# Set-up loads reordered, the first norm's gain and shift folded into the qkv weights, and the activation tables loaded by one-element steps

**Profiler page.** One profiled execution on the slowest core, in us unless ns is written; L12 is line 12 of the kernel. 1 busy time (PEld: TensorE's weight loads), 2 busy tenths in 40 slices (PEclk: granted clock), 3 DMA queues, 4 the chain that ended last, 5 costly groups with the idle time before them and its releaser, 6 DMA issues.

```text
span 832.5 us, 17428 instructions
## 1 busy us (share of the span) xinstructions
PE 666.6 (80%) x6941; PEld 492.2 (59%) x6941; DVE 503.3 (60%) x1225; ACT 339.5 (41%) x773; POOL 132.5 (16%) x243
## 2 busy tenths in 40 slices
PE   3459983777999787888999787888998799884697
PEld 2237852455776556755776556755786478553386
DVE  1534356656544598776544598776544888753666
ACT  0142333275532335455532435455543343453431
POOL 5300115000102233000102133000112130002000
PEclk9759975689998899999998899999998799998799
DMA  7560005000001400000000000000000000000000
GB/s 144 128 109 1 2 1 103 2 1 3 2 2 32 72 2 1 11 5 3 2 2 1 1 2 1 11 6 2 2 2 2 0 1 11 6 2 2 1 2 13
DMA packets 23932, 14.36 MB, mean 17 GB/s; under 512 B 14510, under 2 KB 23726, under 8 KB 23854
## 3 DMA queue, kind: packets, MB, share of 16 engines
q1 hardware_dynamic: 23246, 12.72, 8.0%
q10 hardware_dynamic: 608, 0.55, 0.3%
HBM read 12.18 MB, written 1.09 MB: 16 GB/s over the span
## 4 chain that ended last, share of the span: by engine, by line
PE 54%; DVE 22%; ACT 13%; issue 6%; DMA 1%; POOL 1%; SPq 1%; POOLq 0%; ACTq 0%; DVEq 0%
PE bank L733 8%; PE bank L877 7%; ACT pt L1017 6%; PE bank L822 5%; DVE hid L1541 4%; PE bank L601 4%; PE bank L803 3%; PE bank L715 3%; PE bank L762 3%; PE bank L859 3%; PE bank L721 2%; PE bank L860 2%; DVE gsum L1531 2%; PE bank L716 2%; PE bank L691 2%
## 5 line engine op out<-in xcount | busy, mean ns | idle before, releaser
L1371 DVE TENSOR_REDUCE pmax<-bank 128x1 f32<-128x512 f32 (+14 forms) x252 | 133.7, 541 | 100.2 <-PE bank L765 56.5
L1017 ACT ACTIVATE pt<-bank 128x512 f32<-128x512 f32 (+5 forms) x308 | 136.4, 484 | 113.3 <-PE bank L721 33.9
L859 PE MATMUL bank<-ht_m,wt_hi 128*128 128x384 bf16 (+3 forms) x264 | 89.8, 347 | 33.4 <-DVE hid L1541 32.7
L877 PE MATMUL bank<-w2s,hid 128*128 128x128 f32 (+4 forms) x792 | 106.5, 277 | 0.4 <-DVE hid L1541 0.4
L877 PEld LDWEIGHTS bank<-w2s,hid 128*128 128x128 f32 (+2 forms) x792 | 100.4, 188 | 6.5 <-issue 1.5
L1050 ACT ACTIVATE silu<-bank 128x384 f32<-128x384 f32 (+2 forms) x132 | 59.5, 464 | 101.3 <-PE bank L860 100.4
L733 PE MATMUL bank<-v,pt 128*128 128x65 f32 (+3 forms) x648 | 88.8, 281 | 5.7 <-ACT pt L1017 5.7
L860 PE MATMUL bank<-ht_m,wt_lo 128*128 128x384 bf16 (+3 forms) x264 | 88.8, 343 | 0.0
L733 PEld LDWEIGHTS bank<-v,pt 128*128 128x128 f32 (+3 forms) x648 | 78.5, 187 | 15.2 <-issue 5.0
L1541 DVE TENSOR_TENSOR hid<-bank,silu 128x384 f32<-128x384 f32 (+2 forms) x132 | 65.8, 519 | 34.8 <-ACT silu L1050 34.1
L803 PE MATMUL bank<-fqm,fk 128*128 128x128 bf16 x576 | 61.3, 221 | 16.9 <-ACT pt L1017 15.1
(11 more groups left out here) (242 smaller groups left out, 1241.7 us busy)
## 6 DMA issues: line engine op xcount, KB each, us to landing
xs<-in_x SPq DMA_DIRECT2D x8, 1024.0 KB, 10.6
hid<-in_w SPq DMA_DIRECT2D x4, 320.0 KB
out_dram<-res SPq DMA_DIRECT2D x4, 192.0 KB, 2.3
pt<-bias_ext SPq DMA_DIRECT2D x1, 576.0 KB, 4.3
hid<-in_w SPq DMA_DIRECT2D x1, 340.0 KB, 6.6
hid<-in_tok_w SPq DMA_DIRECT2D x4, 72.0 KB
out_dram<-res SPq DMA_DIRECT2D x4, 64.0 KB, 1.6
const<-in_const ACTq DMA_DIRECT2D x1, 212.5 KB, 3.0
```

Source lines behind the costliest of these rows:

```text
L859: nc.tensor.matmul(dst, wt(wt_hi, first + c, r), ht_m[:, a:z], start=True, stop=False)
L877: last = nc.tensor.matmul(dst[0:w, C * e0:C * (e0 + ne)], hid[0:r, t % 2, c, q0:q0 + w], w2s[0:r, C * blk:C * (blk + ne)], start=(c == 0), ...
L1017: nc.scalar.activation(pt[0:kw, g % PT_RING, 0:m * w], bank[plan.exp_bank[g]][0:kw, 0:m * w], ACT.Exp, scale=scale_).then_inc(s_exp, 1)
L1371: nc.vector.tensor_reduce(parts[:, n:n + 1], bank[g % 2][0:w, 0:cols[1] - cols[0]], AX.X, ALU.max).then_inc(s_red, 1)
```

**Starting point.**

| what | value |
|---|---|
| time, median of three | 829.92 us |
| the profiled execution: its time, its span | 834.3 us, 832.5 us |
| TensorE matmul, VectorE, ScalarE, GpSimd busy | 666.6, 503.3, 339.5, 132.5 us |
| 0 to 18.2 us: TensorE busy, DMA engines' share | 3.69 us, 0.89 |
| 18.2 to 57.2 us (first sample up to its scores): TensorE, VectorE, ScalarE busy, granted clock | 20.76, 15.89, 11.04 us, 0.67 |
| 110 to 165 us: TensorE, VectorE, ScalarE busy | 35.93, 37.04, 19.46 us |
| 270 to 370 us (an expert stage): TensorE, VectorE, ScalarE busy | 81.01, 78.64, 45.15 us |
| 370 to 450 us (attentions): TensorE, VectorE, ScalarE busy | 72.03, 40.97, 37.01 us |

**Reference program.**

```python
def reference(x, txt, ...):                       # x (4, 64, 128, 64), txt (4, 32, 64)
    h = tok(x, W)                                 # windows of 16, rfft, @ W.T: (4, 1024, 64)
    h = concatenate([h, txt], axis=1)             # 1056 tokens of 64
    h = h + attn(layernorm(h))
    h = h + ffn(layernorm(h))
    return h

def attn(x):
    h = layernorm(x) * ln1_g + ln1_b
    q, k, v = split(h @ qkv_w + qkv_b, 3)
    a = softmax(q @ k.T + bias_table[rel_idx]) * scale
    return layernorm((a @ v) @ proj_w + proj_b) * ln2_g + ln2_b

def ffn(x):
    h = rmsnorm(x, ln1_w)
    q, k, v = rope(h @ wq.T), rope(h @ wk.T), h @ wv.T   # 4 heads of 16, 2 key heads
    x = x + causal_attention(q, k, v) @ wo.T
    f = rmsnorm(x, ln2_w)
    w = top2(softmax(f @ router_w.T))                    # of 8 experts
    return x + sum(w[e] * ((silu(f @ w1[e].T) * (f @ w3[e].T)) @ w2[e].T) for e in range(8))
```

**Patch.** The input of a sample is loaded in two halves of eight windows, each with a semaphore of its own; the edge column has a third. The bias table's three short loads are issued by ScalarE ahead of everything else. The large load made from them stays on SyncE behind the input, and the text comes behind the parameters. The gain of the first norm is multiplied into the qkv weights, its shift goes through one small matmul into the qkv bias, and that bias enters as a third matmul from two rows of bf16 high and low parts. The mean over the 64 columns is taken out of the projection's weights and bias, so that the centering step "ln2a" is gone. The qkv evictions of samples 1 to 3 move from VectorE to ScalarE. GpSimd copies the experts' weight blocks ("w2blocks") behind the first norm and no more ahead of it. A one-element Silu follows each router step, and a one-element Exp the last Silu of a stage.

```diff
          [("stack2", k) for k in range(3)], [("stack2", k) for k in range(3, 6)]]
-X_END = [[("aosplit1", 0)], [("turn2", 0)], [("proj", 0), ("proj", 1)], [("ln2a", 0)], [("ln2b", 0)],
+X_END = [[("aosplit1", 0)], [("turn2", 0)], [("proj", 0), ("proj", 1)], [("ln2b", 0)],
          [("ln2c", 0)], [("ln3a", 0)], [("ln3b", 0)], [("ln3c", 0)]]
 MOE_END = [[("down", m) for m in range(a, a + 3)] for a in range(0, 3 * NC, 3)]
-BIAS = [[("wa", 0)], [("relq", 0)], [("relq", 1)], [("relq", 2)]]
+BIAS = [[("relq", 0)], [("wa", 0), ("w2blocks", 0)], [("wb", 0)], [("relq", 1)], [("relq", 2)]]
 WEIGHTS = [[("wt", k)] for k in range(7)] + [[("w2", k)] for k in range(3)]
...
 TOK_AT = [0, 16, 30]
-X_AT = [0, 2, 4, 4, 5, 11, 12, 14, 17, 18, 20, 22, 24, 27, 30, 33]
+X_AT = [0, 2, 4, 5, 11, 12, 14, 17, 18, 20, 22, 24, 27, 30, 33]
 NEXT_AT = [19, 21, 25, 28, 30, 32, 32, 35, 39, 43]
-BIAS_AT = [0, 2, 3, 3]
+BIAS_AT = [2, 3, 5, 6, 8]
 WEIGHTS_AT = [2, 3, 4, 5, 7, 8, 10, 12, 13, 14]
 FIRST_AT = [38, 39, 40]
-START_AT = [5, 7, 8, 10, 12, 13, 15, 16, 16, 16, 16, 16, 16]
+START_AT = [4, 6, 7, 10, 12, 13, 15, 16, 16, 16, 16, 16, 16]
 A12_END = A12[:LAST_A2] + place(A12[LAST_A2:], (Y_MID, MID_AT))
 A12_TOK = A12[:LAST_A2] + place(A12[LAST_A2:], (Y_MID, MID_AT), (TOK_X, TOK_AT))
-SETUP = {"fold", "wa", "wt", "w2blocks", "rel", "relq", "w2"}
+SETUP = {"fold", "wa", "wb", "wt", "w2blocks", "rel", "relq", "w2"}
 SHIFT = {e[0]: n for n, steps in ((2, TOK_X + TOK_HEAD + TOK_TAIL), (1, A1 + X_END + HEADS)) for s in steps for e in s}
...
     return [[(e[0], 0 if e[0] in SETUP else b + SHIFT.get(e[0], 0)) + e[1:] for e in s] for s in steps]
-ORDER = of_pass(-2, [[("fold", 0)], [("w2blocks", 0)], [("rel", 0)]] + TOK_X + place(TOK_HEAD + TOK_TAIL, (BIAS, BIAS_AT)))
+ORDER = of_pass(-2, [[("fold", 0)]] + TOK_X[:1] + [[("rel", 0)]] + TOK_X[1:] + place(TOK_HEAD + TOK_TAIL, (BIAS, BIAS_AT)))
 ORDER += of_pass(-1, A1 + place(X_END + HEADS, (TOK_X + TOK_HEAD, START_AT[:len(TOK_X + TOK_HEAD)]), (WEIGHTS, WEIGHTS_AT)))
...
             return ap.unsqueeze(2).to_broadcast([ap.shape[0], ap.shape[1], n])
-        def load_x(sp, b, s):
+        def load_x(sp, b):
             v = A["x"][b].rearrange("c (u j q) v -> j c u (q v)", j=2, q=HALF)
+            for g in range(2):
+                for j in range(2):
+                    sp.dma_start(xs[64 * j:64 * j + 64, 8 * g:8 * g + 8, :, :].rearrange("p u q v -> p u (q v)"),
+                                 v[j][:, 8 * g:8 * g + 8, :]).then_inc(s_xload[g], 16)
             for j in range(2):
-                sp.dma_start(xs[64 * j:64 * j + 64, :, :, :].rearrange("p u q v -> p u (q v)"),
-                             v[j]).then_inc(s, 16)
-                sp.dma_start(xpad[64 * j:64 * j + 64, :], A["x"][b][:, TIME - 1, :]).then_inc(s, 16)
+                sp.dma_start(xpad[64 * j:64 * j + 64, :], A["x"][b][:, TIME - 1, :]).then_inc(s_xload[2], 16)
...
                 sp.dma_start(dft[:, :], A["dft"]).then_inc(s_w, 16)
-                load_x(sp, 0, s_xload)
-                tab = A["bias_table"]
-                sp.dma_start(ext[:, 0:BIAS_PAD], tab[:, 0:BIAS_PAD]).then_inc(s_ext, 16)
-                sp.dma_start(ext[:, BIAS_PAD:BIAS_PAD + SPAN], tab).then_inc(s_ext, 16)
-                tail = BIAS_LEN - BIAS_PAD - SPAN
-                sp.dma_start(ext[:, BIAS_PAD + SPAN:].unsqueeze(2),
-                             tab[:, SPAN - 1:SPAN].unsqueeze(1).to_broadcast([1, tail, 1])).then_inc(s_ext, 16)
-                sp.wait_ge(s_zero, 1)
-                sp.dma_start(h0[0:TXT, FULL, :], A["txt"][0]).then_inc(s_txt, 16)
+                load_x(sp, 0)
                 sp.wait_ge(s_ext, 48)
                 sp.dma_start(rel[:, :], bass.AP(ext.tensor, 0, [[1, P], [1, BIAS_W]])).then_inc(s_rel, 16)
-                for off, name, n in ((G1, "ln1_g", C), (B1, "ln1_b", C), (BQKV, "qkv_b", 192), (BPROJ, "proj_b", C),
+                for dst, name in ((gain1, "ln1_g"), (shift1, "ln1_b")):
+                    for d in range(2):
+                        sp.dma_start(dst[64 * d:64 * d + 64, :], A[name].rearrange("o c -> c o")).then_inc(s_col, 16)
+                for off, name, n in ((BQKV, "qkv_b", 192), (BPROJ, "proj_b", C),
                                      (G2, "ln2_g", C), (B2, "ln2_b", C), (FW1, "f_ln1", C), (FW2, "f_ln2", C)):
                 sp.dma_start(scale[:, :], A["attn_scale"].to_broadcast([P, 1])).then_inc(s_par, 16)
+                sp.wait_ge(s_zero, 1)
+                sp.dma_start(h0[0:TXT, FULL, :], A["txt"][0]).then_inc(s_txt, 16)
                 sp.dma_start(c2[:, :].rearrange("c (e h) -> c e h", e=NE), A["w2"].rearrange("e c h -> c e h")).then_inc(s_c2, 16)
...
                     last.then_inc(s_tokw, 1)
+                def shift(b, _):
+                    pe.wait_ge(s_wa, 64)
+                    pe.wait_ge(s_col, 64)
+                    pe.wait_ge(s_tokc, 1)
+                    nc.tensor.matmul(bank[4][:, 0:192], shift1[0:C, 0:1].to_broadcast([C, P]), w_a[0:C, 0:192],
+                                     start=True, stop=True).then_inc(s_shift, 1)
                 def weights(b, n):
...
                 def tok(b, g):
-                    if g == 0:
-                        pe.wait_ge(s_xload, 64 * (b + 1))
-                        if b == 0:
-                            pe.wait_ge(s_tokc, 1)
+                    pe.wait_ge(s_xload[g], 32 * (b + 1))
+                    if g == b == 0:
+                        pe.wait_ge(s_tokc, 1)
                     o, _ = job("tok", b, g)
...
                         nc.tensor.matmul(dst, ht[:, P * i:P * i + w], w_hi, start=True, stop=False)
+                        if name == "qkv1":
+                            nc.tensor.matmul(dst, ones[0:REST + 1, 0:w], bias2[:, :], start=False, stop=False)
                         last = nc.tensor.matmul(dst, ht[:, P * i:P * i + w], w_lo, start=False, stop=True)
...
                     pe.wait_ge(s_relb, 1)
+                    if n >= 1:
+                        pe.wait_ge(s_relq, n)
                     a, z = n * BIAS_W // 3, (n + 1) * BIAS_W // 3
                     last.then_inc(s_relt, 1)
-                    pe.wait_ge(s_relq, n + 1)
                 def T1(b, i):
...
                 def V1(b, i, n):
                         pe.wait_ge(s_ao1, NT * b + i)
+                    if b == i == n == 0:
+                        pe.wait_ge(s_relq, 3)
                     if plan.after_down["V1", b, i, n]:
...
                 def load_weights():
+                    tab = A["bias_table"]
+                    act.dma_start(ext[:, 0:BIAS_PAD], tab[:, 0:BIAS_PAD]).then_inc(s_ext, 16)
+                    act.dma_start(ext[:, BIAS_PAD:BIAS_PAD + SPAN], tab).then_inc(s_ext, 16)
+                    tail = BIAS_LEN - BIAS_PAD - SPAN
+                    act.dma_start(ext[:, BIAS_PAD + SPAN:].unsqueeze(2),
+                                      tab[:, SPAN - 1:SPAN].unsqueeze(1).to_broadcast([1, tail, 1])).then_inc(s_ext, 16)
                     act.dma_start(const[:, :], A["const"][:, 0:NCONST]).then_inc(s_const, 16)
...
                     nc.scalar.activation(sq[:, :, :], src[:, :, :], ACT.Square).then_inc(s, 1)
+                def square_proj(b, _):
+                    for k in range(2):
+                        taken(act, "proj", b, k)
+                    nc.scalar.activation(sq[:, :, :], xc[:, :, :], ACT.Square).then_inc(s_sq_x, 1)
                 def square_y(b, _):
                     nc.scalar.activation(sq[:, :, :], x1[:, :, :], ACT.Square).then_inc(s_sq_y, 1)
+                def qkv1(b, k):
+                    if b == 0:
+                        return
+                    o, _, s = job("qkv1", b, k)
+                    n, w = (2, P) if k < 4 else (1, REST)
+                    nc.scalar.copy(qkv[0:w, 2 * k:2 * k + n, :], o[0:w, 0:192 * n].rearrange("p (i n) -> p i n", n=192)).then_inc(s, 1)
                 def split1(b, _):
...
                 def router(b, _):
                     nc.scalar.activation(gate_e[:, :, :], gate_l[:, :, :], ACT.Exp).then_inc(s_gexp, 1)
+                    if b == 0:
+                        act.wait_ge(s_const, 16)
+                    table(ACT.Silu)
+                def table(function):
+                    nc.scalar.activation(early[:, :], const[0:1, K_DESC:K_DESC + 1], function)
                 def up(b, t, c):
...
                                          ACT.Silu).then_inc(s_silu, 1)
+                    if n == 3 * NC - 1 and b + 1 < B:
+                        table(ACT.Exp)
                 steps = {
-                    "tok": tok, "tokT": tokT, "split1": split1, "stack1": stack1, "qkv2": qkv2, "split2": split2, "stack2": stack2,
+                    "tok": tok, "tokT": tokT, "qkv1": qkv1, "split1": split1, "stack1": stack1, "qkv2": qkv2, "split2": split2, "stack2": stack2,
                     "T1": T1, "T2": T2, "V2": V2, "router": router, "up": up,
                     "ln1b": lambda b, _: square(xc, s_cent, plan.count(("ln1a", b), CENTER), s_sq_x),
```

(83 more changed lines are left out.)

**Effect.** Change in run time: +1.7%.

The kernel got slower: 846.73 us (median of 4, 845.34 to 848.44) against 830.97 us for the kernel before. The ratio is 1.0169, with a 95% interval of 1.0145 to 1.0193. A second measurement gave 845.91 against 833.61 us, 1.0136 (1.0101 to 1.0171).

What follows compares the result with a forecast made beforehand. It took a latency chain to bound the start and VectorE to be on the chain of waits in the expert stages. Start 5 + centering 6 + VectorE's relief 2 + tables 1 = 14 us, so 816 us, range 808 to 825.

Steps and rivals of the forecast that it cites:

- the bias matmul: First qkv projection: ten short matmuls of 0.16 us each at the start's clock, with a bias copy about 1.9 us lost.
- the start: From kernel start through the first projection: earlier input and shorter waits, less the bias matmuls, save 5 us in sum.
- the Silu load: ScalarE table load before the Silu steps: only 0.1 us of idle before it, so moving it brings nothing.
- the Exp loads: Three ScalarE table loads of 1.28 us begin behind a wait and can be hidden, half of it real: 1 us saved.
- The first half of the input: At the start: there near 13 us, first patch matmuls run under the second half; 4 us counted in all.
- The bias rows: At the start: table lands near 22 us, and its 3 us on VectorE hold up the second addition instead.
- GpSimd: At the start: weight blocks (4.00 us) and gain (1.39 us) no longer stand ahead of the power; 1.9 us saved.
- The shift of the norm: At the start: the addition of the shift goes, 0.76 us saved.
- The centering: Behind the projection, after the first attention and in three expert stages: 1.8 us each saved, 6 of 7.2 counted.
- VectorE's relief: Shift and qkv evictions leave VectorE in two expert stages (3.6 us each); 1 us net each, 2 us in sum.
- The forecast's rival: Late parameter and text loads delay the first norm 6 us, ScalarE copies its Silu steps 4 a stage: 834; slower given 0.04.

**Why the prediction was wrong.**

The forecast was 816 us, 14 less than before; measured were 846.7, 16 more. It failed on what two details cost, the one-element table steps and the shape of the bias matmul: with the steps out and the bias matmul widened to 128 rows the kernel took 818.2 us, 15 less than the kernel before beside it, and 28 less than the change. Of these 28 us, 20 came back with the steps alone and 8 more with the rows; the rows taken out first brought 11 to 14, and the steps then 14. That the 15 us are close to the 14 of the forecast is in part luck. In the profiles of these two kernels the start brought 2.2 us instead of 5, the three expert stages 9.8 instead of about 6.5, and the stretches between and ahead of them 3.2 where the forecast had 1.5.

**The main cause: the one-element table steps, about 20 us.** A one-element Silu behind each router step and a one-element Exp behind each stage's last Silu were to load the activation tables early. The forecast said that the Silu load has no idle time before it, so that moving it brings nothing, and that the Exp loads can be hidden, for a gain of 1 us. The first half is true and beside the point. The step that failed is that it did not ask what else ScalarE does between the router's exponential and the first Silu. There the first attention of the next sample still makes exponentials, so that the early Silu load throws the Exp table out and it has to come back: 1.28 + 0.20 + 1.28 = 2.76 us, three times, in front of an exponential that the last attention products wait for. Over the whole execution TensorE waited 14.4 us for these exponentials in every kernel with the Silu steps, and 5.7 in every kernel without them. The Exp step, 1.48 us with its load, stands ahead of a copy that TensorE waits for; the copy came 1.8 us behind the last Silu instead of 0.9. With all these steps taken out the kernel took 825.9 us instead of 846 to 847. With the Silu steps alone out it took 833.8, so 12 us are theirs and 8 the Exp steps'. Added to the kernel before, with nothing else, they made it 11 us slower. The Trainium skill, page "ScalarE: Activation LUTs", section "Table sets: the hidden batching unit", has the rule to group activations by table set. The trace agrees with it: with the groups cut into each other there are 14 loads instead of 8.

**The second cause: 33 rows of weights.** The bias of the first qkv projection enters as a third matmul, whose weights had 33 rows. The forecast priced the bias matmul by its columns, 0.16 us at half the clock and 0.8 us for a sample at the full one. The shape of its load was no term of it. Where a load of 128 rows started together with the matmul in front of it, the load of 33 rows started 0.17 us later, and the load of 128 rows behind the 33-row matmul 0.18 us after that one. A tile of the projection took 0.46 us instead of the 0.24 that the same three matmuls take with 128 rows, 9 x 0.22 = 2.0 us for each sample at the full clock. Of that, 1.3 us showed on the path of the first expert stage: from its 23rd to its 33rd Silu 21.2 us passed, and 19.9 with 128 rows. At the start, at half the clock, the projection lasted from 40.26 to 47.9 us, where the two matmuls of before needed from 44.70 to 48.7: 3.7 us longer, where the forecast had 1.9. With 128 rows and the table steps out it lasted from 41.1 to 46.7 us, 1.7 longer than before: the third matmul itself was priced well. With the bias matmul over 128 rows, and nothing else changed, the kernel took 832.6 us. The Trainium skill, page "TensorE: Matmul & The Clock Gate", section "The mechanism", says that a weight load is pulled ahead of running matmuls if its rows don't conflict with theirs or if it goes to the background buffer. In this trace the 128-row loads start with the matmul in front though they use the same rows (331.25 for both, in the kernel with 128 rows), so of the two cases only the second fits them; the 33-row loads, which go to part of the same rows, start 0.17 us behind it (338.32 against 338.15).

**Why the two cost more than their sum of waits.** Counted by waits, the steps are worth about 3 x 2.9 + 3 x 0.9 = 11 us, and that is near what they cost elsewhere: 11 us in the kernel before, 14 in the change with full rows. In the change as made they cost 20. TensorE was busy 11.7 us longer there with the same matmuls, at a mean granted clock of 0.892 against 0.915. Most of it can be read behind the Exp steps. From the last Silu of a stage to the last of the 36 down matmuls behind it, one of three times passes in every trace (in the third stage each of the three is 0.46 us longer):

| kernel | Exp steps | last Silu to last down matmul, first and second stage, us | clock fell, of three stages |
|---|---|---|---|
| before; change without steps, with 33 or with 128 rows | no | 5.55, 5.55 | none |
| before with the steps | yes | 6.45, 6.45 | none |
| change with 128 rows | yes | 8.07, 6.45 | one |
| change with Exp steps alone | yes | 6.45, 8.07 | two |
| change, in both profiles | yes | 8.07, 8.07 | three |

The first 0.9 us is the wait for the copy. The other 1.6 us is TensorE's clock: it ran a part of these matmuls at 1.2 instead of 2.4 GHz. In the kernel with Exp steps alone TensorE stood for 1.2 us in both stages; in the first the granted clock stayed at 1.00 over these matmuls and the stage took 71.5 us, in the second it was 0.79 and the stage took 74.5, while without the step both took 70.4 to 70.7. So a fall cost about 3 us a stage, and the three stages of the change were 4.0, 3.8 and 2.7 us longer than without the steps, of which the waits are 0.9 each: about 8 us are the clock, and with the 11 of the waits this makes 19. The clock never fell there without an Exp step, and with one it fell in eight of nine stages with 33-row loads (both profiles of the change counted) and in one of six without them. Why the same wait brings a fall in one stage and none in another stays open.

A second part is open as well. In both profiles of the change the clock was lower from 55 to 80 us (0.65 and 0.62, against 0.83 without the steps and 0.78 with the Exp steps alone), ahead of the first of the steps, where these kernels run the same instructions. It rose from 0.5 to 1 near 72.7 and 74.0 us instead of 63.6 and 65.9, and from the first exponential to the sixth 11.05 us passed instead of 6.97 and 7.88. These 3 to 4 us are in what came back when the steps were taken out, but no step has run by then, and their cause is not shown. With the 19 they make 22 to 23 us, where the profiled executions differ by 25.4 us and the medians by 20.8.

**The start: 5 us forecast, 0.8 measured to the first exponential (2.2 to 2.4 with full rows).**
- The first half of the input was to land near 13 us, and 4 us were counted for it. It landed at 17.2, and the rest of it at 22.8, later than the whole did before (18.1); the norm began at 29.8 us instead of 32.0, so that 2.2 us went. The three bias-table loads put on ScalarE's queue held back its other loads by 2.6 us. They now share the DMA engines with the input: the 212.5 KB of constants took 8.5 us from issue to landing, before 3.0. The engines also moved less in all: 66 GB/s from 0 to 5 us and 104 from 5 to 10, before 140 and 199; why is not shown. The forecast had priced the first half as half of the old load, with nothing beside it.
- The bias rows: forecast near 22 us, landed at 24.0. VectorE took them between the first and second addition, as forecast.
- GpSimd: forecast 1.9 us. From the end of the centering to the scaling by the power 3.9 us passed, before 5.8. That was right.
- The shift of the norm (0.76 us) went, as forecast. But before the projection VectorE's new bias steps end at 40.0 us, 0.3 behind the turned tokens.

**The centering and VectorE's relief, 6 and 2 us forecast.** From the end of the projection's addition to the square 0.1 us passes, before 1.9: the 1.8 us are gone. In the kernel without table steps the three expert stages are 3.2, 2.7 and 3.1 us shorter than before (73.6, 73.4, 63.2 to 70.4, 70.7, 60.1), 9 in all, where the forecast had about 4.5 for the centering and 2 for the evictions. A part of the surplus is the clock: in the kernel before it fell to between 0.5 and 0.7 from 332 to 336 us in the first stage and from 520 to 524 in the second, and in the same places of the kernel without table steps it stayed at 1.00. Behind the first attention, where the forecast had the other 1.5, 0.8 us went: from the end of the projection's addition to the scaling by the power 6.5 us passed in the change, before 7.3; the square began 0.9 us behind the addition there, after casts of weights on ScalarE.

**The way to the other side.** The forecast's rival was late parameters and slow evictions on ScalarE, 834 us. It named neither of the two causes. The parameters and the text landed in time (by 27.2 us, the norm began at 29.8). For the evictions on ScalarE TensorE's weight loads stood idle for 1.8 us in all over three samples, in the kernel with 128 rows, where the rival had 4 us a stage.

**What to carry to other kernels.**

Before a table load is put early, list the engine's own instructions between the old place and the new one: a single function of the other set in between turns one load into three. Look at the starts of the weight loads where their row counts differ within a run of matmuls; here filling 33 rows up to 128 with zeros halved the time of a tile. When delays on TensorE's path come together, look at the granted clock and the busy time of the same matmuls before adding up the waits, and expect costs that depend on the order in which they are taken out.

**What the runs showed of the hardware.**

- A table load took 1.28 us, and the activation behind it began 0.01 us later (275.34 + 1.28, then 276.63). The Trainium skill, page "ScalarE: Activation LUTs", section "What ACT_TABLE_LOAD costs", counts about 1.38 us of drain more for each switch. No such time lies between the instructions here; the traced 1.28 us decides.
- A weight load of 33 rows behind a matmul of 128 rows started 0.17 us after that matmul, at the full clock, and the next matmul another 0.01 later. A load of 128 rows in the same place started with the matmul, so that a matmul of 192 columns followed every 0.08 us.
- Loads issued 2.6 us later on a second queue landed 8 to 10 us later (the constants at 11.8 instead of 3.7 us, the next load of constants at 15.9 instead of 5.7). The input was by then being issued on the first queue; that this is the reason is argued, not shown.
- A stop of TensorE of 1.2 us, behind the same instructions, was followed by a granted clock of 1.00 in one stage and of 0.79 in the next of the same execution (the kernel with Exp steps alone). The same stretch of matmuls took 6.45 and 8.07 us.
